# A graph network's scatter test: pairs of equal destinations, or destinations that rise over the partitions

### What does this kernel compute?

```
xn  = layernorm(x)
h   = mish(concat(xn[src], xn[dst], edge_attr) @ W1 + b1)
msg = mish(h @ W2 + b2)
agg = segment_sum(msg, dst, num_segments=1250)
x   = x + layernorm(xn + mish(concat(xn, agg) @ W3 + b3) @ W4 + b4) * gamma + beta
q   = layernorm(x) @ Wq + bq                       # 8 heads, each 8 best of 256 x 256 keys
x   = x + sum_k relu(layernorm(x) . w_down[i_k]) * softmax(scores)_k * w_up[i_k]
```

### What does the change do?

The test "is any pair of destinations in a column equal" is replaced by "is the destination of every partition smaller than that of the next", computed once for all 170 columns before the tile loop. A second copy of the destinations is loaded, moved up by one partition. The count goes through the same matmul with ones, now in TensorE's second tile and in a bank that is used in the third. The pairwise test moves unchanged into `resolve()`, at the head of the general version. The plain version reads the destinations from `dsti` in place of `sidx`, with the same copy.

```diff
-                load_row(0)
+                sp.dma_start(dstn[0:R - 1, :], dst_cols[1:R, :]).then_inc(c_idx, 16)
                 for t in range(3, NT):
                     load_x(t)
-                load_row(1)
                 for t in range(NT):
                     store(t)
-                    if t + 2 < NT:
-                        load_row(t + 2)
...
-                def doubles(t):
...
-                    for k in range(CPT):
-                        need(dve, n_dup, t * CPT + k - 3)
-                        dve.scalar_tensor_tensor(
-                            hit[:, k % 4, :], rows0[0:R, t % 2, k * R:(k + 1) * R], dc[:, k:k + 1],
-                            before[0:R, 0:R], ALU.is_equal, ALU.mult,
-                            accum_out=cnt[:, t * CPT + k:t * CPT + k + 1]).then_inc(n_dup, 1)
...
+                def rising():
+                    dve.wait_ge(c_idx, 48)
+                    dve.tensor_copy(dstf[:, :], dsti[:, :]).then_inc(n_sx, 1)
+                    dve.tensor_copy(dnf[0:R - 1, :], dstn[0:R - 1, :]).then_inc(n_sx, 1)
+                    dve.wait_ge(n_sx, 2)
+                    dve.tensor_tensor(falls[0:R - 1, :], dstf[0:R - 1, :], dnf[0:R - 1, :], ALU.is_ge).then_inc(n_sx, 1)
+                    dve.wait_ge(n_sx, 3)
+                    dve.tensor_reduce(cnts[0:R - 1, :], falls[0:R - 1, :], AX, ALU.add).then_inc(n_cs, 1)
                 for t in range(3):
                     stats(t)
                     if t:
                         normal(t - 1)
-                dve.wait_ge(c_idx, 32)
-                dve.tensor_copy(dstf[:, :], dsti[:, :]).then_inc(n_sx, 1)
+                rising()
                 for t in range(NT):
                     if t + 3 < NT:
                         stats(t + 3)
                     if t + 2 < NT:
                         normal(t + 2)
-                    doubles(t)
-                    if t == NT - 1:
-                        dve.wait_ge(n_dup, ET)
-                        dve.tensor_reduce(cnts[:, :], cnt[:, :], AX, ALU.add).then_inc(n_cs, 1)
                     keep_q(t)
-                dve.wait_ge(n_any, 1)
-                dve.tensor_scalar(shared[:, :], banks[0][0:1, 0:1], 1.0, None, ALU.min).then_inc(n_sh, 1)
+                    if t == 0:
+                        dve.wait_ge(n_any, 1)
+                        dve.tensor_scalar(shared[:, :], pq_bank(2, 1)[0:1, 0:1], 1.0, None, ALU.min).then_inc(n_sh, 1)
...
                 for t in range(NT):
                     if t + 1 < NT:
                         turn(t + 1)
+                    if t == 1:
+                        pe.wait_ge(n_cs, 1)
+                        pe.matmul(pq_bank(2, 1)[:, 0:1], ones[0:R - 1, :], cnts[0:R - 1, :],
+                                  start=True, stop=True).then_inc(n_any, 1)
+                    if t == 2:
+                        pe.wait_ge(n_sh, 1)
...
-                pe.wait_ge(n_cs, 1)
-                pe.wait_ge(n_xt, NT)
-                pe.matmul(banks[0][:, 0:1], ones[:, :], cnts[:, :], start=True, stop=True).then_inc(n_any, 1)
...
-                            dve.tensor_copy(six[:, k:k + 2], sidx[:, bass.ds(t + 4 * i, 2)]).then_inc(e_sci, 1)
+                            goal = dsti if plain else sidx
+                            dve.tensor_copy(six[:, k:k + 2], goal[:, bass.ds(t + 4 * i, 2)]).then_inc(e_sci, 1)
...
-        two_of_a_node = nc.values_load(shared[:, :], min_val=0, max_val=1)
-        with nc.If(two_of_a_node == 0):
+        not_rising = nc.values_load(shared[:, :], min_val=0, max_val=1)
+        with nc.If(not_rising == 0):
             edges(True)
         with nc.Else():
+            resolve()
             edges(False)
```

More of the change, by code:

```diff
@@ L84, in gnn_peer_kernel @@
         ones = sb("ones", [R, 128])
-        cnt = sb("cnt", [R, ET])
+        dstn = sb("dstn", [R, ET], i32)
         cnts = sb("cnts", [R, 1])
@@ L134, in gnn_peer_kernel @@
         zero, at = carve(at, R, D)
-        rows0, at = carve(at, 128, 2, CPT * R)
-        rows0 = rows0.bitcast(i32)
+        dnf, at = carve(at, R, ET)
+        falls, at = carve(at, R, ET)
         st, at = carve(at, R, 2, 6)
@@ L139, in gnn_peer_kernel @@
         lv, at = carve(at, R, NT, 2)
[L140 to L143, removed]
         assert at <= WIDE
@@ L164, in load_w1 @@
                                  W1[m * D:(m + 1) * D, :].rearrange("(k p) n -> p k n", p=128)).then_inc(c_w1[m], 16)
[L166 to L170, removed]
                 def store(t):
@@ L608, in _, with resolve, doubles @@
                     run(pe, step)
-        two_of_a_node = nc.values_load(shared[:, :], min_val=0, max_val=1)
-        with nc.If(two_of_a_node == 0):
+        def resolve():
+            at = 0
+            rows0, at = carve(at, 128, 2, CPT * R)
+            rows0 = rows0.bitcast(i32)
+            dc, at = carve(at, R, CPT)
+            dd, at = carve(at, R, CPT)
+            mm, at = carve(at, R, CPT)
+            cnt, at = carve(at, R, ET)
+            hit, at = carve(at, R, 4, R)
+            n_rx = sem("n_rx")
+            with nc.Block() as block:
+                @block.sync
+                def _(sp):
+                    for t in range(NT):
+                        need(sp, n_dup, (t - 1) * CPT)
+                        sp.dma_start(rows0[:, t % 2, :],
+                                     dst_row[0:1, t * (CPT * R):(t + 1) * (CPT * R)]
+                                     .to_broadcast([128, CPT * R])).then_inc(n_row[t % 2], 16)
+                @block.vector
+                def _(dve):
+                    def doubles(t):
+                        need(dve, n_rx, t)
+                        dve.tensor_copy(dc[:, :], dstf[:, t * CPT:(t + 1) * CPT]).then_inc(n_dc, 1)
+                        dve.wait_ge(n_dc, t + 1)
+                        dve.wait_ge(n_row[t % 2], 16 * (t // 2 + 1))
+                        for k in range(CPT):
+                            need(dve, n_dup, t * CPT + k - 3)
+                            dve.scalar_tensor_tensor(
+                                hit[:, k % 4, :], rows0[0:R, t % 2, k * R:(k + 1) * R], dc[:, k:k + 1],
+                                before[0:R, 0:R], ALU.is_equal, ALU.mult,
+                                accum_out=cnt[:, t * CPT + k:t * CPT + k + 1]).then_inc(n_dup, 1)
+                        dve.tensor_scalar(dd[:, :], dc[:, :], -1.0, dummy[:, 0:1], ALU.mult, ALU.add).then_inc(n_dd, 1)
+                        dve.wait_ge(n_dup, (t + 1) * CPT)
+                        dve.wait_ge(n_dd, t + 1)
+                        dve.scalar_tensor_tensor(mm[:, :], cnt[:, t * CPT:(t + 1) * CPT], 0.0, dd[:, :],
+                                                 ALU.is_gt, ALU.mult).then_inc(n_m, 1)
+                        dve.wait_ge(n_m, t + 1)
+                        dve.tensor_tensor(sidx[:, t * CPT:(t + 1) * CPT], mm[:, :], dc[:, :], ALU.add).then_inc(n_rx, 1)
+                    for t in range(NT):
+                        doubles(t)
+                    dve.wait_ge(n_rx, NT)
```

### What does the profiler show before the change?

One profiled execution on the slowest core, in us unless ns is written; L12 is line 12 of the kernel. 1 busy time (PEld: TensorE's weight loads), 2 busy tenths in 40 slices (PEclk: granted clock), 3 DMA queues, 4 the chain that ended last, 5 costly groups with the idle time before them and its releaser, 6 DMA issues.

```text
span 2054.2 us, 26744 instructions
## 1 busy us (share of the span) xinstructions
PE 1786.1 (87%) x5262; PEld 837.6 (41%) x5262; DVE 1472.6 (72%) x3926; ACT 1078.8 (53%) x1779; POOL 1373.2 (67%) x1186
## 2 busy tenths in 40 slices
PE   7759999999999999995869897979797979798877
PEld 3324444444444444442434343535353535353432
DVE  6856888888887888884366776767676777676854
ACT  1167998998999999895113232323232323232221
POOL 2075888888888888883055777767676767676774
PEclk9979999999999999998889999999898999899998
DMA  9785888888888888885067999999999999998997
GB/s 347 267 295 129 166 171 168 168 170 168 170 168 170 172 166 171 168 168 81 31 251 274 357 347 358 347 342 364 344 344 338 329 348 345 344 346 328 390 389 276
DMA packets 177597, 527.71 MB, mean 257 GB/s; under 512 B 22142, under 2 KB 33278, under 8 KB 176096
## 3 DMA queue, kind: packets, MB, share of 16 engines
q0 software_dynamic: 145600, 475.08, 76.2%
q1 hardware_dynamic: 29488, 47.25, 6.6%
q10 hardware_dynamic: 2416, 4.46, 0.6%
HBM read 465.94 MB, written 60.76 MB: 256 GB/s over the span
## 4 chain that ended last, share of the span: by engine, by line
PE 30%; DVE 10%; issue 6%; DMA 4%; ACT 1%; POOL 1%; DVEq 0%; POOLq 0%; ACTq 0%; SPq 0%
PE bank L1144 16%; PE bank L1040 4%; PE bank L1087 4%; PE bank L1099 4%; DMA wide<-in_w_du,w 4%; DVE wide L1009 2%; DVE wide L912 1%; POOL wide L747 1%; DVE w L963 1%; DVE wide L970 1%; DVE wide L968 1%; DVE w L971 1%; PE bank L1034 1%; DVE w L958 1%; DMA wide<-agg_d 1%
## 5 line engine op out<-in xcount | busy, mean ns | idle before, releaser
L747 POOL DMA_INDIRECT wide<-in_w_du,w x620 | 670.3, 1081 | 375.2 <-PE bank L1144 149.9
L1144 PE MATMUL bank<-wide 128*128 128x512 f32 x1240 | 578.4, 625 | 94.4 <-ACT wide L869 94.4
L604 PE MATMUL bank<-w,wide 128*128 128x512 f32 x1360 | 621.2, 600 | 0.0
L1009 DVE SCALAR_TENSOR_TENSOR wide<-wide 128x512 f32<-128x512 f32 x620 | 405.6, 694 | 168.1 <-DMA wide<-in_w_du,w 158.4
L1144 PEld LDWEIGHTS bank<-wide 128*128 128x128 f32 x1240 | 245.0, 200 | 415.8 <-issue 276.0
L604 PEld LDWEIGHTS bank<-w,wide 128*128 128x128 f32 x1360 | 245.3, 190 | 308.1 <-issue 307.9
L464 POOL DMA_INDIRECT agg_d<-wide x170 | 289.6, 1704 | 68.0 <-issue 26.5
L869 ACT ACTIVATE wide<-ident,w 128x128 f32<-128x128 f32 x640 | 212.8, 393 | 210.8 <-DVE w L1016 117.3
L450 POOL DMA_INDIRECT wide<-P_d,wide x170 | 204.9, 1205 | 135.8 <-DVE wide L536 84.9
L561 DVE SCALAR_TENSOR_TENSOR wide<-wide 128x1024 f32<-128x1024 f32 (+1 forms) x174 | 209.1, 1201 | 63.0 <-ACT wide L494 62.8
L491 ACT ACTIVATE wide<-wide 128x1024 f32<-128x1024 f32 (+1 forms) x174 | 179.3, 1031 | 95.6 <-DVE wide L522 89.1
(11 more groups left out here) (114 smaller groups left out, 1606.7 us busy)
## 6 DMA issues: line engine op xcount, KB each, us to landing
wide<-in_dst_row SPq DMA_DIRECT2D x10, 1088.0 KB, 10.6
wide<-in_w_du,w POOLq DMA_INDIRECT x620, 6.2
agg_d<-wide POOLq DMA_DIRECT2D x22, 256.0 KB, 18.2
wide<-in_ea_t SPq DMA_DIRECT2D x85, 64.0 KB, 3.3
wide<-in_x SPq DMA_DIRECT2D x20, 256.0 KB, 6.7
wide<-agg_d SPq DMA_DIRECT2D x20, 256.0 KB, 4.2
w1a<-in_W SPq DMA_DIRECT2D x4, 1024.0 KB, 11.5
wide<-P_d,wide POOLq DMA_INDIRECT x170, 4.4
```

Source lines behind the costliest of these rows:

```text
L604: last = pe.matmul(Wb[t % 2][0:R, :], hT[:, t % 2, k, 0:R], w2[:, k, :], start=(k == 0), stop=(k == KC - 1))
L747: pool.indirect_dma_start(out=ring[k], out_offset=None, in_=w_du, in_offset=bass.IndirectOffsetOnAxis(ap=idx[:, s, j:j + 1], axis=0), boun ...
L1009: dve.scalar_tensor_tensor(junk[:, j % 2, :], ring[j % RING][:, 0:D], 1.0, xc[:, s, :], ALU.mult, ALU.mult, accum_out=inner[:, h % 2, k:k ...
L1144: pe.matmul(banks[s][0:R, :], dg[:, j % DSLOTS, 0:R], ring[j % RING][:, D:2 * D], start=(j == 0), stop=(j == PICKS - 1)).then_inc(f_pe, 1)
```

### How fast was the old version?

| what | value |
|---|---|
| time, median of 3 runs | 2054.99 us (2054.61 to 2060.59) |
| profiled execution: its own time, and the span of its trace | 2055.98 us, 2054.2 us |
| busy share: TensorE, VectorE, ScalarE, GpSimd | 87%, 72%, 53%, 67% |
| first edge instruction, start of the second stage | 102.27 us |
| TensorE busy from 31 to 90 us | 54.59 of 59.00 us |
| loads of `dst_row` in the first stage | 10 of 1088 KB |

### Did it help?

Run time stayed within half a per cent, down by 0.49%.

The kernel with the change took 2048.5 us (median of 9 runs, 2040.62 to 2053.17); the kernel before took 2058.42 us (9 runs, 2053.08 to 2064.91; the 2054.99 us above are the median of the first three). The ratio is 0.9951, 95% interval 0.9931 to 0.9971: 10 us less, between 6 and 14.

The account below looks back on a forecast made before the run. The prediction took TensorE to bound the first stage, with VectorE close behind. Its terms, 4.4 + 3.8 - 0.6 = 7.6 us, taken from 2054.99 gave 2047.4 us, expected between 2043.5 and 2050.5.

Parts of the forecast that it names:

- The first stage is what changes, and its gain is passed on: Node projections of ten tiles: only this stage changes, and its 7.6 us gain passes on in full to the edge stage.
- TensorE is the bound, with VectorE close behind: In the first stage, TensorE was said to bound, VectorE close behind; most of the 47.2 us of compares buys nothing.
- About 4.4 us of TensorE's waits for VectorE go: In the first stage's tiles, TensorE's transposes stop waiting for normalised rows held behind the compares: about 4.4 us gained.
- 3.8 us between TensorE's end and VectorE's last eviction: At the first stage's end, VectorE's last eviction no longer waits behind the pairwise test and starts with ScalarE's: 3.8 us gained.
- 0.6 us for the product of counts and ones put between two tiles: In the first stage's tile loop, the moved product was charged to TensorE as 0.6 us lost.
- "The transfers did not hold the matmuls, so I credit nothing.": In the first stage, removing the ten broadcast loads of pairwise rows was credited with no gain.
- The way to slower: the new product and the new load hold the first tiles, and the edge stage loses some us: First tiles and edge stage: TensorE held several us, edge stage at another clock phase; about 2062 us, chance of slower 0.04.

### Why was the prediction right in its time and wrong in its cause?

**The main cause.** The change is worth 10 us (9.09 in the traces' first stage) because it takes VectorE's waits for late row loads, the broadcast rows of destinations that the compares read, out of its program order: four waits, 9.2 us in all. The compares' time was not the cause: with the compares alone put back on resident data the edge stage, the second of the kernel, began at 93.26 us (93.18 with the change, 102.27 before). The traffic was not either: with the loads alone put back it began at 94.63. With both put back it began at 107.78. The kernel before with seven row buffers in place of two, so that its loads are issued earlier, and with every compare kept, reached 94.12 and a time ratio of 0.9951, that of the change.

**Why waits of VectorE cost the whole stage.** The timelines of TensorE and of VectorE in the kernel before:

```profile
15.12 8.32 PE L350 MATMUL bank<-w1a,wide 128*128 128x512 f32 x16
...
38.33 7.03 PE L350 MATMUL bank<-w1a,wide 128*128 128x512 f32 x16
45.20 0.60 PE L336 MATMUL bank<-ident,wide 128*128 128x128 f32 x4
45.64 7.03 PE L350 MATMUL bank<-w1a,wide 128*128 128x512 f32 x16
53.72 0.66 PE L336 MATMUL bank<-ident,wide 128*128 128x128 f32 x4 [1.05 <-DVE wide L278]
54.21 7.03 PE L350 MATMUL bank<-w1a,wide 128*128 128x512 f32 x16
63.26 0.66 PE L336 MATMUL bank<-ident,wide 128*128 128x128 f32 x4 [2.01 <-DVE wide L278]
63.75 7.03 PE L350 MATMUL bank<-w1a,wide 128*128 128x512 f32 x16
72.13 0.66 PE L336 MATMUL bank<-ident,wide 128*128 128x128 f32 x4 [1.35 <-DVE wide L278]
```

```profile
18.66 0.35 DVE L297 SCALAR_TENSOR_TENSOR wide<-wide,before 128x128 f32<-128x128 int32 x1
...
26.02 0.35 DVE L297 SCALAR_TENSOR_TENSOR wide<-wide,before 128x128 f32<-128x128 int32 x1
```

Undisturbed, a tile took 7.31 us on TensorE (38.33 to 45.64) and 7.36 us on VectorE (18.66 to 26.02 us between the first compares of tiles 0 and 1). Two engines this close ran side by side at a cost of 0.08 us where no load was waited for, but the slower one cannot make up a wait until its work gets shorter, as it does in the last tiles, which have no later rows to normalise. Each late load therefore stayed in VectorE's lag, reached TensorE through the normalised rows, and what was left of it, 3.83 us, came out at the last eviction.

**Point by point.**

- *The first stage is what changes, and its gain is passed on.* Right: the edge stage began 9.09 us earlier, the third stage 9.89 us.
- *TensorE is the bound, with VectorE close behind.* Not where it mattered: without waits VectorE's tile was the longer one, 7.36 against 7.31 us, and with them the first compares of tiles 1 to 5 followed each other at 9.66, 10.40, 9.90 and 8.86 us (26.02, 35.68, 46.08, 55.98, 64.84), so VectorE set the pace there. TensorE bounds the stage only with the change.
- *About 4.4 us of TensorE's waits for VectorE go.* Right that they go, and mis-sized: the three waits (1.05, 2.01 and 1.35 us) cost more than their idle time. From a tile's first matmul to the next transposes it is 6.87 us undisturbed (38.33 to 45.20), and it was 8.08 (45.64 to 53.72), 9.05 (54.21 to 63.26) and 8.38 us (63.75 to 72.13) with them: 4.90 us, and the transposes behind a wait were 0.05 us longer each, 5.05 in all. With 0.08 us that the first tile is shorter and less 0.22 for the new product, that is the 4.92 us by which the stretch from the first matmul to TensorE's end shrank (78.74 to 73.82), within rounding.
- *3.8 us between TensorE's end and VectorE's last eviction.* Right in size: 3.83 before, 0 after. It was the rest of the lag and not the test's place at the end: with seven row buffers and the test still there, the eviction followed its matmuls at once and the edge stage came 4.59 us behind it, as with the change.
- *0.6 us for the product of counts and ones put between two tiles.* Mis-sized: from the transposes of the second tile to the next ones it is 7.53 us (22.85 to 30.38) in place of 7.31 without the product, so it costs 0.22. The 0.35 us by which the first matmuls start earlier were in no term.
- *"The transfers did not hold the matmuls, so I credit nothing."* This is the step that failed. They held the compares, the compares held the normalised rows, and those held the matmuls. The group of compares had 9.2 us of idle time whose releaser was given as "issue", and the prediction passed over it; it took the 47.2 us of compares standing in VectorE's order for the reason. By the prediction's reasoning, loads issued earlier with all compares kept would bring nothing; they brought 8.15 us. That the sum came out near was luck of the edit, which removes the compares and their loads at once: 7.6 us told, 9.09 in the traced stage, 9.9 between the medians. That the time came within 1.1 us (2047.4 told, 2048.5 measured) was luck too: it was counted from 2054.99, a median of three runs that lies 3.4 us below that of nine.
- *The way to slower: the new product and the new load hold the first tiles, and the edge stage loses some us.* The load did hold VectorE, which waited 3.42 us for it, and the fourth tile's statistics began at 18.28 in place of 17.20 us. It cost nothing: VectorE, rid of its compares, then still waited 3.51 us for TensorE before the first eviction. The edge stage did not lose: 872.54 us to the third stage's first work, 873.34 before.

**Why the loads were late.** From 24 to 66 us, while the 22 writes of zeros to the tables of the sum (256 KB each), a 1 MB load of weights and the row loads were on their way, the DMA engines' busy share was 0.97. From 66 to 90 us it was 0.80. After 66 us VectorE idled ahead of its compares only twice, 0.77 and 0.52 us, and these compares began 6.5 us behind the issue of their load (79.06 to 85.58 and 85.59 to 92.15). The other way round, without the row loads the zeros landed 11.1 us after their issue (median) in the kernel after, in place of 18.2. The Trainium skill, DMA: Bandwidth & Descriptors, section "Queues, rings and completion order", states that each DMA engine takes turns between the queues that have work for it, packet by packet. By that, row loads on one queue and zeros on another slow each other, and the trace agrees in that the loads of tiles 2 to 5 came 10 to 13 us after their issue in that stretch. That the zeros are the reason is argued; no run here took them away.

### What carries over to other kernels?

Before an engine's busy time is called a cost, read what it waited for inside that work: two engines that need 7.31 and 7.36 us a tile cost next to nothing beside each other (0.08 us here), but 9.2 us of late loads in the order of the slower one cost the stage 8.15 to 9.09 us. An idle time labelled with no releaser should be looked up in the program: it may be a load. And where a helper's loads are late, issuing them further ahead can be worth nearly as much as taking the helper away (the next stage began at 94.12 against 93.18 us here, and at 102.27 with the late loads).

### What did the runs show that was not expected?

- A small load can stop a queue. Behind the new 84 KB load of 127 partitions the next issue, a row load, took 7.13 and 7.49 us in the two runs with row loads put back (0.43 in the kernel before, which has no such load), and the seven x loads took 10.38 us to issue in the kernel after (5.18 before). Its data were first used 12.7 us after the issue began (17.22 - 4.53 in the kernel after). The Trainium skill, DMA: Bandwidth & Descriptors, section "Why a DMA increments its semaphore by 16 and not by 1", says that the number of engines of a copy from such a queue is the largest up to 16 that divides the partitions, so 127 partitions put everything on one engine. The held queue agrees with it, but the late use alone does not show it: the 85 KB loads of 128 partitions issued just ahead took 9.3 us to land in the kernel before, and no run here loaded 128 partitions in its place. In the kernel after this is hidden behind TensorE's first tile.
- With loads and compares both back, TensorE's granted clock fell after its two longest waits inside the loop, 2.86 and 3.22 us; it was 0.50, the level of 1.2 GHz, from 49.3 to 51.0 us. The columns below are the stretch, its length, busy times by engine, the granted clock, the DMA share and GB/s. The 16 matmuls of those tiles took 8.44 and 8.73 us in place of 7.03; VectorE, which did not wait for them, set the end of that stage. In the kernel before, waits of up to 2.01 us in the loop left the clock at 1.00, the level of 2.4 GHz.

```profile
49.00:57.50 8.50, 8.50 (x19) 3.80 (x18) 7.13 (x42) 0.60 (x1) 0.00 (x0) 0.82 1.04 416
57.50:65.00 7.50, 7.49 (x21) 3.29 (x19) 4.08 (x29) 1.47 (x4) 0.00 (x0) 1.00 1.03 408
...
68.50:77.50 9.00, 9.00 (x23) 3.92 (x21) 7.34 (x43) 0.64 (x2) 0.00 (x0) 0.81 0.67 217
```
